# Loads, sums of zeros and instruction orders rearranged in a conditioned two-layer kernel

### Which function is being tuned?

```python
def _layer_norm(x, gamma, beta, eps=1e-05):
    mean = jnp.mean(x, axis=(-2, -1), keepdims=True)
    var = jnp.mean(jnp.square(x - mean), axis=(-2, -1), keepdims=True)
    return (x - mean) * jax.lax.rsqrt(var + eps) * gamma + beta
...
h = _noise_encoding(t, E)                 # sin and cos, (16, 128)
h = jax.nn.silu(h @ W1 + b1)              # (16, 512)
h = h @ W2 + b2                           # (16, 512)
scale = (h @ Wsc + bsc)[:, None, :]
shift = (h @ Wsh + bsh)[:, None, :]
out = jax.nn.silu(scale * _layer_norm(x, gamma, beta) + shift)    # x: (16, 256, 256)
out = out @ W_in + b_in
out = jax.nn.silu(scale * _layer_norm(out, gamma, beta) + shift)
out = out @ W_out + b_out
return out + x
```

### Which lines change?

gamma and the x of pair 1 are sent ahead of w2. On TensorE the product with W1 comes ahead of all statistics of pair 0 with more sums of zeros behind it, the sums of zeros stand in more places (27 in all, 23 before), and the statistics are gathered in 16 products (17 before): mean of pair 1 with variance of pair 0, mean of pair 3 with variance of pair 2. VectorE measures pair 1 right behind pair 0. The orders of all engines, and the tables that count along them, are written anew; the arithmetic is the same. The core of the diff:

```diff
-STATS = ((('mean1', 0),), (('var1', 0),), (('mean1', 1),), (('var1', 1),), (('mean1', 2),), (('var1', 2),), (('mean2',
-    0), ('mean1', 3)), (('mean2', 1),), (('vars', 0), ('var1', 3)), (('mean1', 4),), (('var1', 4), ('mean2', 2),
...
+STATS = ((('mean1', 0),), (('var1', 0), ('mean1', 1)), (('var1', 1),), (('mean1', 2),), (('mean1', 3), ('var1', 2)),
+    (('mean2', 0),), (('var1', 3),), (('vars', 0), ('mean2', 1)), (('mean1', 4), ('vars', 1)), (('var1', 4), ('mean2',
...
             sp.dma_start(w1_sb[:], w1).then_inc(w1_in, 16)
-            sp.dma_start(w2_sb[:], w2).then_inc(w2_in, 16)
             sp.dma_start(gamma_sb[:], gamma).then_inc(gamma_in, 16)
             sp.dma_start(x_sb[:, 1], x[1]).then_inc(x_in[1], 16)
+            sp.dma_start(w2_sb[:], w2).then_inc(w2_in, 16)
             sp.dma_start(wss_sb[:, 0:KH - 1], wss[:, 0:KH - 1]).then_inc(wss_in, 16)
...
             power(0)
             centre1(0, 1)
-            pool.wait_ge(gamma_in, 16)
-            weigh_gamma(0, 1)
-            pool.wait_ge(beta_in, 16)
-            weigh_beta(0, 1)
             power(1)
             centre1(1, 1)
+            pool.wait_ge(gamma_in, 16)
+            pool.wait_ge(beta_in, 16)
+            weigh_gamma(0, 1)
+            weigh_beta(0, 1)
             weigh_gamma(1, 1)
             weigh_beta(1, 1)
...
             activate1(0, 1, 0)
+            activate1(1, 0, 0)
+            sum_w_in(0)
+            sum_w_in(1)
             activate1(0, 1, 1)
-            sum_w_in(0)
-            activate1(1, 0, 0)
-            sum_w_in(1)
             activate1(1, 0, 1)
...
             bn_stats1(0, 0)
+            dve.wait_ge(eps_set, 1)
             bn_stats1(0, 1)
-            dve.wait_ge(eps_set, 1)
             aggregate1(0, 1)
+            bn_stats1(1, 0)
             aggregate1(0, 0)
+            bn_stats1(1, 1)
             deviation(0)
+            aggregate1(1, 0)
+            aggregate1(1, 1)
             spread1(0, 0)
...
             bn_stats1(3, 1)
             bn_stats1(3, 0)
+            aggregate1(3, 1)
+            aggregate1(3, 0)
             dve.wait_ge(wsum_ready, C)
             weigh_rowsum0(0)
-            aggregate1(3, 0)
-            aggregate1(3, 1)
             weigh_rowsum1(0)
             stats1_variance(2)
+            deviation(3)
+            negate_mean(3)
+            dve.wait_ge(b_in_c_ready, 1)
             bn_stats1(4, 1)
-            dve.wait_ge(b_in_c_ready, 1)
             mean_shift2(0)
...
             warm(8)
+            pe.wait_ge(consts_set, 2)
             mean_of_b_in()
-            warm(5)
+            warm(3)
             hidden1()
-            pe.wait_ge(consts_set, 2)
+            warm(4)
             stats(0)
+            warm(4)
+            stats(1)
             warm(1)
             hidden2_rows()
-            stats(1)
+            stats(2)
             hidden2()
-            warm(5)
-            stats(2)
+            warm(1)
             cond_rows_begin()
             cond_rows_end()
+            warm(2)
+            conditioning()
+            warm(3)
+            pe.wait_ge(win_in, 16)
+            warm(1)
+            layer1_half(0, 0, 0, 0)
+            layer1_half(0, 1, 0, 0)
             stats(3)
-            conditioning()
-            warm(4)
-            pe.wait_ge(win_in, 16)
-            layer1_half(0, 1, 0, 0)
-            layer1_half(0, 0, 0, 0)
-            stats(4)
...
```

More of the change, by code:

```diff
@@ new lines @@
+Y_DONE = ((0, 1), (0, 0), (1, 1), (1, 0), (2, 1), (2, 0), (3, 0), (3, 1), (4, 1), (4, 0), (5, 1), (5, 0), (6, 1), (6,
+    0), (7, 0), (7, 1))
+O_DONE = ((0, 1, 0, 2), (0, 0, 0, 2), (1, 1, 0, 2), (1, 0, 0, 2), (2, 1, 0, 2), (2, 0, 0, 2), (3, 0, 0, 2), (3, 1, 0,
+    2), (4, 1, 0, 2), (4, 0, 0, 2), (7, 0, 0, 1), (7, 1, 1, 1), (7, 1, 0, 1), (5, 0, 0, 2), (5, 1, 0, 2), (6, 0, 0,
+    2), (6, 1, 0, 2), (7, 0, 1, 1))
+FINISHED = ((0, 1, 0, 2), (0, 0, 0, 2), (1, 1, 0, 2), (1, 0, 0, 2), (2, 0, 0, 2), (2, 1, 0, 2), (3, 0, 0, 2), (4, 1,
+    0, 2), (3, 1, 0, 2), (7, 0, 0, 1), (4, 0, 0, 2), (7, 1, 1, 1), (5, 1, 0, 2), (5, 0, 0, 2), (6, 0, 0, 2), (7, 1, 0,
+    1), (6, 1, 0, 2), (7, 0, 1, 1))
@@ L77 @@
[L77 to L84, removed]
@@ new lines @@
+NORMALISED = ((0, 0), (0, 1), (1, 0), (1, 1), (2, 0), (2, 1), (3, 1), (3, 0), (4, 0), (4, 1), (5, 0), (5, 1), (7, 0),
+    (7, 1), (6, 1), (6, 0))
+SCALED_DVE = ((0, 0, 1, 1), (1, 0, 0, 2), (0, 0, 0, 1), (2, 0, 0, 2))
+Z1_DVE = ((0, 0, 0, 1), (0, 0, 1, 1), (1, 0, 0, 2), (2, 0, 0, 2))
+SHIFTED_DVE = ((2, 1), (4, 1), (4, 0), (5, 0), (6, 1), (7, 1))
+CENTRED_ACT = ((5, 0), (4, 1), (6, 1))
+ACT1 = ((0, 0, 0), (0, 0, 1), (0, 1, 0), (1, 0, 0), (0, 1, 1), (1, 0, 1), (1, 1, 0), (1, 1, 1), (2, 0, 1), (2, 0, 0),
+    (2, 1, 0), (2, 1, 1), (3, 0, 0), (3, 0, 1), (3, 1, 0), (3, 1, 1), (4, 1, 0), (4, 1, 1), (4, 0, 0), (4, 0, 1), (5,
+    1, 0), (5, 0, 0), (5, 0, 1), (5, 1, 1), (6, 1, 0), (6, 0, 0), (6, 0, 1), (6, 1, 1), (7, 1, 1), (7, 1, 0), (7, 0,
+    0), (7, 0, 1))
@@ new lines @@
+SQUARES = ((0, 0, 0), (0, 1, 0), (0, 0, 1), (0, 1, 1), (1, 0, 0), (1, 0, 1), (1, 1, 0), (1, 1, 1), (2, 0, 0), (2, 1,
+    1), (2, 1, 0), (2, 0, 1), (3, 0, 1), (3, 1, 1), (3, 0, 0), (3, 1, 0), (4, 0, 0), (4, 1, 0), (4, 0, 1), (4, 1, 1),
+    (5, 0, 1), (5, 1, 0), (5, 1, 1), (5, 0, 0), (6, 1, 1), (6, 0, 1), (6, 0, 0), (6, 1, 0), (7, 0, 1), (7, 0, 0), (7,
+    1, 0), (7, 1, 1))
+ACT2 = ((0, 0, 0), (0, 1, 0), (0, 0, 1), (0, 1, 1), (1, 0, 1), (1, 1, 0), (1, 0, 0), (1, 1, 1), (2, 0, 0), (2, 1, 0),
+    (2, 1, 1), (2, 0, 1), (3, 1, 0), (3, 0, 0), (3, 0, 1), (3, 1, 1), (4, 0, 1), (4, 0, 0), (4, 1, 0), (5, 0, 0), (4,
+    1, 1), (5, 0, 1), (7, 0, 0), (7, 1, 0), (7, 0, 1), (7, 1, 1), (5, 1, 0), (5, 1, 1), (6, 1, 1), (6, 1, 0), (6, 0,
+    0), (6, 0, 1))
@@ L348, in _ @@
             power(3)
+            centre1(3, 0)
             power(4)
-            centre1(3, 0)
+            weigh_gamma(3, 0)
             centre1(3, 1)
-            weigh_gamma(3, 0)
+            weigh_beta(3, 0)
             weigh_gamma(3, 1)
-            weigh_beta(3, 0)
             weigh_beta(3, 1)
             power(5)
+            weigh_gamma(5, 0)
+            weigh_gamma(4, 1)
             power(6)
+            centre1(4, 0)
+            weigh_gamma(4, 0)
             centre1(5, 1)
-            centre1(4, 0)
-            weigh_gamma(4, 1)
-            weigh_gamma(4, 0)
+            power(7)
             weigh_gamma(5, 1)
-            weigh_gamma(5, 0)
             weigh_beta(5, 1)
-            power(7)
+            weigh_gamma(6, 1)
             power(8)
             centre1(6, 0)
-            weigh_gamma(6, 1)
             power(9)
             weigh_gamma(6, 0)
-            centre1(7, 0)
             weigh_beta(6, 0)
@@ L456, in _ @@
             copy_cond_rows()
+            act.wait_ge(eps_set, 1)
             copy_beta()
@@ L492, in _ @@
+            activate2(1, 0, 1)
             square2(2, 1, 1)
+            activate2(1, 1, 0)
             square2(2, 1, 0)
-            square2(2, 0, 0)
+            activate2(1, 0, 0)
             square2(2, 0, 1)
-            activate2(1, 1, 0)
-            activate2(1, 0, 0)
             activate2(1, 1, 1)
-            activate2(1, 0, 1)
+            activate1(4, 1, 0)
+            activate1(4, 1, 1)
+            centre1(6, 1)
+            activate1(4, 0, 0)
             square2(3, 0, 1)
+            activate1(4, 0, 1)
@@ L515, in _ @@
             square2(4, 0, 0)
             square2(4, 1, 0)
+            square2(4, 0, 1)
+            activate2(2, 0, 0)
             activate2(2, 1, 0)
-            activate2(2, 0, 0)
             activate2(2, 1, 1)
-            square2(5, 0, 0)
             activate2(2, 0, 1)
+            square2(4, 1, 1)
             activate1(6, 1, 0)
+            activate1(6, 0, 0)
+            activate1(6, 0, 1)
+            activate1(6, 1, 1)
+            activate2(3, 1, 0)
+            square2(5, 0, 1)
@@ L523, in _ @@
+            activate2(3, 0, 0)
+            activate2(3, 0, 1)
+            activate2(3, 1, 1)
             square2(5, 1, 0)
             square2(5, 1, 1)
-            activate1(6, 0, 0)
-            activate1(6, 0, 1)
-            activate2(3, 1, 0)
-            activate1(6, 1, 1)
-            square2(5, 0, 1)
-            activate2(3, 0, 0)
+            activate1(7, 1, 1)
+            square2(5, 0, 0)
             activate1(7, 1, 0)
-            activate1(7, 1, 1)
             activate1(7, 0, 0)
+            square2(6, 1, 1)
@@ L558, in _ @@
+            activate2(6, 1, 1)
+            activate2(6, 1, 0)
+            activate2(6, 0, 0)
             activate2(6, 0, 1)
-            activate2(6, 0, 0)
-            activate2(7, 1, 0)
         @block.vector
@@ L799, in _ @@
+            stats1_variance(3)
+            dve.wait_ge(beta_ps_ready, 1)
+            weight2(0, 0, 0)
+            add_beta(2, 1)
+            variance2(0)
+            mean_shift2(1)
             weight2(0, 1, 0)
+            weight2(0, 0, 1)
             weight2(0, 1, 1)
             bn_stats1(5, 0)
-            aggregate1(4, 0)
```

(240 more changed lines are left out.)

183 lines of the change are left out of this document (68 added, 115 removed), and 14 rows, old and new, of tables (PRODUCTS, STATS).

### What does the profiler show before the change?

One profiled execution on the slowest core, in us unless ns is written; L12 is line 12 of the kernel. 1 busy time (PEld: TensorE's weight loads), 2 busy tenths in 40 slices (PEclk: granted clock), 3 DMA queues, 4 the chain that ended last, 5 costly groups with the idle time before them and its releaser, 6 DMA issues.

```text
span 77.7 us, 1187 instructions
## 1 busy us (share of the span) xinstructions
PE 71.9 (93%) x280; PEld 37.1 (48%) x281; DVE 63.1 (81%) x188; ACT 56.3 (73%) x177; POOL 43.9 (57%) x54
## 2 busy tenths in 40 slices
PE   3999798899989999999999999999999999999950
PEld 1367546486453544345445444345353445654420
DVE  1077689999999999999999989993999999219560
ACT  4201712798999999999999999999999998700000
POOL 6000068997969999999997999999030120000000
PEclk9999999999999999999999999999999999999999
DMA  1799999999900000033030030070000035602844
GB/s 3 261 439 391 426 398 402 404 401 413 390 27 0 4 0 0 0 135 135 0 135 0 0 143 4 0 270 0 4 4 0 0 135 197 256 19 110 295 163 174
DMA packets 5047, 11.92 MB, mean 154 GB/s; under 512 B 688, under 2 KB 1200, under 8 KB 4912
## 3 DMA queue, kind: packets, MB, share of 16 engines
q1 hardware_dynamic: 4896, 11.33, 38.3%
q10 hardware_dynamic: 144, 0.52, 1.6%
HBM read 7.65 MB, written 4.19 MB: 153 GB/s over the span
## 4 chain that ended last, share of the span: by engine, by line
PE 68%; DMA 12%; DVE 7%; SPq 5%; ACT 3%; issue 2%; ACTq 0%
PE acc L1014 32%; PE acc L994 30%; DMA x_sb<-x_dram 12%; PE acc L1024 4%; DVE bn L605 4%; PE stat L972 2%; ACT squares L445 2%; SPq L281 1%; DVE act L684 1%; ACT act L427 1%; DVE o_sb L732 1%; SPq L280 1%; SPq L282 1%; SPq L279 1%; SPq L278 1%
## 5 line engine op out<-in xcount | busy, mean ns | idle before, releaser
L427 ACT ACTIVATE act<-act,cond 128x256 f32<-128x256 f32 x64 | 35.6, 603 | 1.4 <-DVE cond L598 0.4
L994 PE MATMUL acc<-act,win_sb 128*128 128x512 f32 x56 | 26.2, 603 | 0.0
L1014 PE MATMUL acc<-act,wout_sb 128*128 128x512 f32 x56 | 25.7, 598 | 0.0
L315 POOL TENSOR_TENSOR rstd<-variance,minus_half 128x2 f32<-128x2 f32 (+1 forms) x14 | 10.4, 747 | 16.9 <-DVE variance L656 9.0
L329 POOL TENSOR_TENSOR act<-act,gamma_sb 128x512 f32<-128x512 f32 x13 | 16.4, 1279 | 0.4
L732 DVE SCALAR_TENSOR_TENSOR o_sb<-acc,const_sb,x_sb 128x512 f32<-128x512 f32 (+1 forms) x18 | 12.0, 683 | 4.4 <-PE acc L1014 4.1
L1014 PEld LDWEIGHTS acc<-act,wout_sb 128*128 128x128 f32 x56 | 10.2, 190 | 10.7 <-issue 7.4
L994 PEld LDWEIGHTS acc<-act,win_sb 128*128 128x128 f32 x56 | 9.9, 190 | 10.9 <-issue 5.3
L445 ACT ACTIVATE squares<-acc,shift 128x256 bf16<-128x256 f32 x32 | 14.7, 470 | 0.0
L721 DVE SCALAR_TENSOR_TENSOR act<-acc,shift,gamma_sb 128x256 f32<-128x256 f32 x32 | 14.5, 476 | 0.2 <-ACT squares L445 0.2
L727 DVE SCALAR_TENSOR_TENSOR act<-act,rstd,beta_ps 128x512 f32<-128x512 f32 x16 | 11.8, 740 | 0.0
(11 more groups left out here) (67 smaller groups left out, 54.0 us busy)
## 6 DMA issues: line engine op xcount, KB each, us to landing
x_sb<-x_dram SPq DMA_DIRECT2D x7, 512.0 KB, 12.7
out_dram<-o_sb SPq DMA_DIRECT2D x14, 256.0 KB, 2.0
w_sb<-w_dram SPq DMA_DIRECT2D x1, 1024.0 KB, 6.2
wss_sb<-wss_dram SPq DMA_DIRECT2D x1, 768.0 KB, 8.7
x_sb<-x_dram ACTq DMA_DIRECT2D x1, 512.0 KB, 4.0
out_dram<-o_sb SPq DMA_DIRECT2D x4, 128.0 KB, 2.0
w_sb<-w_dram SPq DMA_DIRECT2D x1, 256.0 KB, 4.2
gamma_sb<-gamma_dram SPq DMA_DIRECT2D x1, 256.0 KB, 6.4
```

Source lines behind the costliest of these rows:

```text
L315: nc.gpsimd.tensor_tensor(rstd[:, i, 0:k], variance[:, i, 0:k], minus_half[:, 0:k], ALU.pow).then_inc(rstd_ready, 1)
L427: return nc.scalar.activation(buf[:, c, b], buf[:, c, b], ACT.Silu, bias=cond[:, 1, c, i:i + 1], scale=cond[:, 0, c, i:i + 1], **kw)
L994: mm = nc.tensor.matmul(y_slot(p, c)[:].rearrange("p b s -> p (b s)"), win_sb[:, k, c * P:(c + 1) * P], act1[:, p, k].rearrange("p b s -> ...
L1014: mm = nc.tensor.matmul(bank_of(("O", p, c, 0, BP))[:].rearrange("p b s -> p (b s)"), wout_sb[:, k, c * P:(c + 1) * P], act2[:, p, k].rear ...
```

### How fast was the old version?

| | |
|---|---|
| median of 3 runs | 79.63 us (79.4 to 79.71) |
| the profiled execution's own time | 79.5 us |
| its span in the profile | 77.7 us |
| TensorE busy | 71.9 us, 93% |
| VectorE busy | 63.1 us, 81% |
| ScalarE busy | 56.3 us, 73% |
| GpSimd busy | 43.9 us, 57% |
| chain that ended last | PE 68%, DMA 12%, DVE 7%, SPq 5%, ACT 3%, issue 2% |

### Did it help?

Change in run time: +1.1%.

The changed kernel takes 80.41 us (median of 4 runs, 80.31 to 80.62) against 79.67 us beside it: a ratio of 1.0107, interval [1.0086, 1.0129]. The medians are 0.74 us apart; the interval of the ratio means 0.69 to 1.03 us. Its profiled execution took 80.49 us and its span is 78.7 us, against 77.7. One profile further down, of the run with the late part rearranged, is of an execution far from that kernel's median (83.04 against 80.57 us); only its rows behind the start of its first layer are read, where its products run at the usual pace.

What follows compares the result with a forecast made beforehand. TensorE was taken to bound the kernel; +0.2 for conditioning, +0.5 to +0.7 for the squares, -0.87 and -0.1 summed to about zero, giving 79.7 us, range 78.7 to 80.9.

Steps and rivals of the forecast that it cites:

- its four terms: Conditioning +0.2 us, pair 0's squares +0.5 to +0.7, one pair-1 product earlier -0.87, one statistics product fewer -0.1; sum about zero.
- TensorE bounds the kernel, and the tail behind is untouched: From 22.24 to 74.83 us TensorE is busy 52.55 of 52.59 us; only earlier arrival can win there.
- The first layer still starts at 15.15 us, as the same bytes lie ahead of W_in: First layer's start, when W_in lands: the loads ahead are only reordered, so 15.15 us stays.
- w2 about 1.2 us later, the conditioning 0 to 0.3: Front: w2 lands about 1.9 us later, its product begins about 1.2 later, conditioning ends 0 to 0.3 behind 14.06 us.
- Pair 1's earlier measurement isn't passed on: VectorE measures pair 1 in idle time, but pair 2's x, measured at 14.36 us, arrives no sooner: no gain.
- The first square of pair 0 0.5 us later: First square, at 20.24 us before, comes about 0.5 us later because its shift stands behind other work.
- 0.87 us back for one product of pair 1 done earlier, and 0.1 for a statistics product fewer: TensorE before pair 0's squares are needed: one more pair-1 product gains 0.87 us; one statistics product fewer, about 0.1.
- The strongest way to slower: ScalarE, late with pair 0's squares, feeds pair 2 late, nothing makes it good: 80.6 us; no separate chance given.

### Why the kernel became slower, and where the prediction failed

The change made the kernel 0.74 us slower by the medians (80.41 against 79.67 us), 1.07% by the ratio; 79.7 us had been predicted, between 78.7 and 80.9, with the best chance, 0.39, on slower by over 0.5%. The time lies in the range, but the range is 2.2 us wide: its four terms add up to -0.27 to -0.07 us, and several of them missed.

The main cause is the new order of work behind the conditioning chain. With the old loads and orders up to the end of that chain and only the orders behind it new, the kernel took 80.18 us against 79.56: 0.62 us, the larger part. The new loads and orders up to there alone cost 0.36. In the profile the loss behind the conditioning shows in two places: TensorE stands inside rows that count as busy, waiting for ScalarE (ten products 4.63 us instead of 4.39, two 1.09 instead of 0.86, four 1.92 instead of 1.72, less 0.22 that the kernel before lost at another place: 0.45 us), and the last stores end 0.2 us later behind the last products, as four finishing steps stand back to back there. With the stop in the four products mended and the finishing steps put apart again, the stop moved on, the tail of the execution profiled was as short as before the change, and the kernel still took 80.57 us against 79.57. That it is these stops that cost the time is thus read from the rows, and not shown by a run.

Point by point:

- *TensorE bounds the kernel, and the tail behind is untouched.* The first half held, the second failed. A busy share of 52.55 of 52.59 us doesn't keep a stretch from growing: after the change it shows 52.59 of 52.59 and holds 0.45 us more of standing. The orders were new there and in the tail as well, and the last stores came 0.2 us later.
- *The first layer still starts at 15.15 us, as the same bytes lie ahead of W_in.* It started at 15.66. 0.22 us of it is a sum of zeros newly placed behind the wait for W_in, which was in the diff. The other 0.29 is a later landing of W_in. With the new front alone W_in released TensorE at 15.10 us, and over the kernels profiled it did so at 14.98 to 15.37 with the old loads and 15.10 to 15.44 with the new ones; whether the order of the loads has a part in it stays open.
- *w2 about 1.2 us later, the conditioning 0 to 0.3.* The product with W2 came 1.70 later, the conditioning 0.42: right in kind, too small in size. That so little was passed on is owed to the rest of the new front; which of its moves did it was not separated. With the loads moved alone the kernel took 81.98 us, 2.5 more, with TensorE at half its clock from about 10 to 14 us.
- *Pair 1's earlier measurement isn't passed on.* Right: pair 2's came at 14.74 us instead of 14.36.
- *The first square of pair 0 0.5 us later, as its shift stands behind a product that waits for pair 3, two small steps and a measurement.* It came 0.78 later, but for another reason: the shift began 0.05 us after the statistics product it needs had ended. That product was late by the first layer's start and by a stop of 0.44 us that the prediction didn't have: TensorE stood at 19.08 us for a silu of pair 0 that ScalarE now does behind a silu of pair 1 and both sums of W_in.
- *0.87 us back for one product of pair 1 done earlier, and 0.1 for a statistics product fewer.* Here the sum went wrong. The product did cover the late squares: the 0.34 us that TensorE had stood for them are gone. But a product done earlier isn't a product saved: it wins back only what TensorE stood there, and the stop of 0.44 us took that away again. From the first layer's start to the sum of pair 0's squares, that product left out, it took 7.01 us instead of 7.09, and from there to the last four products 51.04 instead of 50.66.
- *The strongest way to slower: ScalarE, late with pair 0's squares, feeds pair 2 late, 80.6 us.* The size is near what came, and of the stops inside busy rows the one of 0.24 us in ten products is pair 2's. It is a part only: the stops of 0.23 and 0.20 us lie at the second products of pairs 0 and 3. With new orders behind 20 us only, a kernel that stood 0.62 us above the one before, the squares were moved 0.85 us earlier; it then stood 0.43 above, with overlapping intervals; now ScalarE stood 0.49 us for VectorE's normalised pair 2, and TensorE still 0.30 us for ScalarE.

What stays open is which of the moves behind the conditioning cost most. Kernels made of old and new orders bring waits of their own at the cut. Cut at 20 us the kernel lost the same 0.62 us, but ScalarE stood 0.88 us for a shift there, 0.24 in the changed kernel; cut at 35 us kernels lost 1.0 to 2.1 us in all, with GpSimd in the chain that ended last. They can't be read for the place. The two repairs speak for the orders as a whole rather than for one misplaced step, but two repairs don't prove it.

### What carries over to other kernels?

In a stretch where one engine looks full, compare rows of the same count and operation before saying that nothing can be lost there; the waits of the weight loads tell whom TensorE stood for. A piece of work done earlier counts as a gain only where the bounding engine stood idle before; otherwise it is the same work in another order. When five hand-written orders are replaced at once, read the end of the diff as closely as its front, and ask of each moved load what TensorE does until it lands. A kernel made of halves of two orders can hold waits that neither has, so look for them before its time is read.

### What did the runs show of the hardware?

Moving w2 behind 768 KB without new sums of zeros, and one statistics product ahead of W2's, cost 2.5 us where its product came only 1.4 us later (10.03 against 8.61 us): TensorE was busy four tenths of the slice from 8 to 10 us, the two slices behind were granted 0.5 of the clock, W2's product took 1.65 us instead of 1.08, and five sums of zeros 1.88 us where five at the full clock took 1.24 (in the kernel with new orders behind 20 us only). In the changed kernel, with products of zeros in those gaps, the granted clock stayed at 9 tenths or more in every slice, and the whole new front alone cost 0.36 us.

The idle time ahead of a weight load isn't the time that TensorE stands: 0.65 us of it went with 0.09 us in eight products, 0.80 with 0.24 in ten.
